# One stage for projection and routing in layer 2 of a four-layer transformer kernel

## The diff under test

The projection and the router of layer 2 become one stage, and its code is written out chunk by chunk. The router's logits and the sigmoid come first, and DVE's router operations stand between those of the four chunks. The bf16 parts get two buffers. The Q and K tiles of the first two attention steps are loaded inside the stage, between the stores of the chunks. The choice's one-hot tensor (`same`) is kept in `branchT` and the sigmoids in `val`; the five DVE operations that make the experts' normalised weights move to the start of the experts' stage. The transfers of the experts' weights are issued at the start of the attention's first half, and the mask is loaded in the new stage in place of the setup and cast at its end. The router of layer 0 loses only its branches for layer 2.

The diff, cut to its core:

```diff
-def project_qkv(nc, g, qk, Vp, Q, K, qscale):
+def project_and_route(nc, g, qk, Vp, Q, K, landed, r, experts, top, qscale, table):
 
 
 
     s = open_scope(nc, g)
     ps = g.ps
+    E, KC = experts, top
+    MOST = NT // P
+    TE = TILES * E
+    LOGITS, TRI, ONES, OWNER, VB = 2, 2, 3, 4, 4
...
-        parts = s.sb("parts", [P, 2, 3, CH], BF16)
+        parts = s.sb("parts", [P, 2, 2, 3, CH], BF16)
+        same = r.same
+        scaled = s.sb("scaled", [P, KC, TILES, E])
+        hot = scaled[:, 1]
...
         @block.sync
         def _(sp):
-            with sp.Fori(0, NCH) as c:
+            def store(c):
                 for j in range(2):
                     sp.wait_ge(lo_done, c * 2 + (j + 1))
-                    dst = qk[j].rearrange("s p n -> p s n")[:, :, bass.ds(c * CH, CH)]
-                    sp.dma_start(dst, parts[:, j, :, :]).then_inc(stored[j], 16)
+                    dst = qk[j].rearrange("s p n -> p s n")[:, :, c * CH:(c + 1) * CH]
+                    sp.dma_start(dst, parts[:, c % 2, j, :, :]).then_inc(stored[j][c % 2], 16)
+            sp.dma_start(mask[:], table).then_inc(maskl, 16)
+            store(0)
+            store(1)
+            sp.wait_ge(tiles_cleared, 4)
             for j in range(2):
-                sp.wait_ge(stored[j], 16 * NCH)
+                for e in range(2):
+                    sp.wait_ge(stored[j][e], 16)
+            stage_heads(sp, nc, qk, Q[0], K[0], 0, landed[0])
+            store(2)
+            stage_heads(sp, nc, qk, Q[1], K[1], 1, landed[1])
+            store(3)
+            for j in range(2):
+                for e in range(2):
+                    sp.wait_ge(stored[j][e], 16 * NCH // 2)
 
         @block.gpsimd
         def _(pool):
@@ -526,50 +578,155 @@
 
         @block.tensor
         def _(pe):
+            def chunk(c):
+                for j in range(2):
+                    if c:
+                        pe.wait_ge(wholed, (c - 1) * 2 + (j + 1))
+                    nc.tensor.matmul(ps[:, j, :], wqk[:, j, :], g.xnT[:, c * CH:(c + 1) * CH], start=True, stop=True).then_inc(product, 1)
             pe.wait_ge(g.const, CONSTANTS)
             for i in range(TILES):
-                mm = nc.tensor.matmul(ps[:, 4 + i // 4, (i % 4) * P:(i % 4 + 1) * P], g.xnT[:, i * P:(i + 1) * P], wv[:],
+                mm = nc.tensor.matmul(ps[:, LOGITS, i * E:(i + 1) * E], g.xnT[:, i * P:(i + 1) * P], wr[:], start=True, stop=True)
+            mm.then_inc(logits, 1)
+            chunk(0)
+            for i in range(TILES):
+                mm = nc.tensor.matmul(ps[:, VB + i // 4, (i % 4) * P:(i % 4 + 1) * P], g.xnT[:, i * P:(i + 1) * P], wv[:],
                                       start=True, stop=True)
                 if i % 4 == 3:
                     mm.then_inc(vproduct, 1)
-            with pe.Fori(0, NCH) as c:
-                for j in range(2):
-                    pe.wait_ge(wholed, c * 2 + j)
-                    nc.tensor.matmul(ps[:, j, :], wqk[:, j, :], g.xnT[:, bass.ds(c * CH, CH)],
-                                     start=True, stop=True).then_inc(product, 1)
+            chunk(1)
+            chunk(2)
+            pe.wait_ge(hotd, 1)
+            flat = hotb[:].rearrange("p i e -> p (i e)")
+            nc.tensor.matmul(ps[:, ONES, 0:TE], ones[:], flat, start=True, stop=True).then_inc(counted, 1)
+            nc.tensor.matmul(ps[:, TRI, 0:TE], tri[:], flat, start=True, stop=True).then_inc(counted, 1)
+            chunk(3)
+            pe.wait_ge(owned, 1)
+            pe.wait_ge(written, 1)
+            nc.tensor.matmul(ps[0:1, OWNER, 0:P], owner[:], g.ident[:], start=True, stop=True).then_inc(oturned, 1)
 
         @block.scalar
         def _(act):
-            with act.Fori(0, NCH) as c:
+            def chunk(c):
                 for j in range(2):
                     act.wait_ge(wholed, c * 2 + (j + 1))
-                    act.wait_ge(stored[j], c * 16)
-                    nc.scalar.copy(parts[:, j, 0, :], whole[:, j, :]).then_inc(hi_done, 1)
+                    if c >= 2:
+                        act.wait_ge(stored[j][c % 2], 16)
+                    nc.scalar.copy(parts[:, c % 2, j, 0, :], whole[:, j, :]).then_inc(hi_done, 1)
                 for j in range(2):
                     act.wait_ge(rest_done, c * 2 + (j + 1))
-                    nc.scalar.copy(parts[:, j, 1, :], rest[:, j, :]).then_inc(mid_done, 1)
+                    nc.scalar.copy(parts[:, c % 2, j, 1, :], rest[:, j, :]).then_inc(mid_done, 1)
+            act.wait_ge(copied, 1)
+            nc.scalar.activation(r.val[:], logit[:], ACT.Sigmoid).then_inc(sigmoid, 1)
+            for c in range(NCH):
+                chunk(c)
+            act.wait_ge(oturned, 1)
+            nc.scalar.copy(r.owner[:], ps[0:1, OWNER, 0:P]).then_inc(ocopied, 1)
+            act.wait_ge(ocopied, 1)
 
         @block.vector
         def _(dve):
-            dve.wait_ge(g.const, CONSTANTS)
-            nc.vector.tensor_copy(g.maskb[:], g.mask[:]).then_inc(maskd, 1)
-            for q in range(TILES // 4):
+            done = Count(ve)
+            def then(instruction):
+                done.inc(instruction)
+                done.wait(dve)
+            wide = lambda a: a[:, :, None].to_broadcast([P, TILES, E])
+            def values(q):
                 dve.wait_ge(vproduct, q + 1)
-                nc.vector.tensor_tensor(Vp[:, 4 * q:4 * q + 4, :], ps[:, 4 + q, :].rearrange("p (i n) -> p i n", n=P),
+                nc.vector.tensor_tensor(Vp[:, 4 * q:4 * q + 4, :], ps[:, VB + q, :].rearrange("p (i n) -> p i n", n=P),
                                         bv[:, None, :].to_broadcast([P, 4, P]), ALU.add).then_inc(written, 1)
-            with dve.Fori(0, NCH) as c:
+            def take(c):
                 for j in range(2):
                     dve.wait_ge(product, c * 2 + (j + 1))
-                    dve.wait_ge(lo_done, c * 2)
+                    if c:
+                        dve.wait_ge(lo_done, c * 2)
                     nc.vector.tensor_scalar(whole[:, j, :], ps[:, j, :], bias[:, j:j + 1], qscale if j == 0 else 1.0,
                                             ALU.add, ALU.mult).then_inc(wholed, 1)
+            def take_rest(c):
                 for j in range(2):
                     dve.wait_ge(hi_done, c * 2 + (j + 1))
-                    nc.vector.tensor_tensor(rest[:, j, :], whole[:, j, :], parts[:, j, 0, :], ALU.subtract).then_inc(rest_done, 1)
+                    nc.vector.tensor_tensor(rest[:, j, :], whole[:, j, :], parts[:, c % 2, j, 0, :], ALU.subtract).then_inc(rest_done, 1)
+            def take_last(c):
                 for j in range(2):
                     dve.wait_ge(mid_done, c * 2 + (j + 1))
-                    nc.vector.tensor_tensor(parts[:, j, 2, :], rest[:, j, :], parts[:, j, 1, :], ALU.subtract).then_inc(lo_done, 1)
+                    nc.vector.tensor_tensor(parts[:, c % 2, j, 2, :], rest[:, j, :], parts[:, c % 2, j, 1, :], ALU.subtract).then_inc(lo_done, 1)
+            def find(a, b):
+                for i in range(a, b):
+                    done.inc(nc.vector.max_index(idx8[:, i, :], top8[:, i, :], biased[:, i, :]))
+            def choose(a, b):
+                for k in range(a, b):
+                    done.inc(nc.vector.tensor_tensor(same[:, k], iota[:, None, 0:E].to_broadcast([P, TILES, E]), wide(idxf[:, :, k]), ALU.is_equal))
+            dve.wait_ge(g.const, CONSTANTS)
+            done.inc(nc.vector.memset(one[:], 1.0))
+            done.inc(nc.vector.tensor_scalar(number[:], token[:, 0:1], -float(DUMP), None, ALU.add))
+            done.inc(nc.vector.tensor_scalar(steps[:], iota[:, 0:MOST], float(P), None, ALU.mult))
+            dve.wait_ge(logits, 1)
+            nc.vector.tensor_copy(logit[:], ps[:, LOGITS, 0:TE].rearrange("p (i e) -> p i e", e=E)).then_inc(copied, 1)
+            take(0)
+            dve.wait_ge(sigmoid, 1)
+            then(nc.vector.tensor_tensor(biased[:], r.val[:], br[:, None, :].to_broadcast([P, TILES, E]), ALU.add))
+            for i in range(TILES):
+                done.inc(nc.vector.max(top8[:, i, :], biased[:, i, :]))
+            done.wait(dve)
+            take_rest(0)
+            find(0, TILES // 2)
+            take_last(0)
+            values(0)
+            values(1)
+            find(TILES // 2, TILES)
+            done.wait(dve)
+            values(2)
+            values(3)
+            take(1)
+            then(nc.vector.tensor_copy(idxf[:], idx8[:]))
+            choose(0, 2)
+            take_rest(1)
+            choose(2, KC)
+            done.wait(dve)
+            take_last(1)
+            take(2)
+            for k in range(1, KC - 1):
+                then(nc.vector.tensor_tensor(hot, hot if k > 1 else same[:, 0], same[:, k], ALU.add))
+            nc.vector.tensor_tensor(hotb[:], hot, same[:, KC - 1], ALU.add).then_inc(hotd, 1)
+            take_rest(2)
+            dve.wait_ge(counted, 1)
+            then(nc.vector.tensor_copy(tot[:], ps[:, ONES, 0:TE].rearrange("p (i e) -> p e i", e=E)))
 ```

(130 more changed lines are left out.)

## The program it belongs to

```python
def _L2_attn_ref(x, W_qkv, b_qkv, W_proj, b_proj):
    B, L, C, H = (8, 128, 128, 16)      # the shapes below are read from x
    Bb, Ll, Cc = x.shape                # 2, 1024, 128
    d = Cc // H
    q, k, v = jnp.split(x @ W_qkv + b_qkv, 3, axis=2)
    ...
    attn = jnp.einsum('bhid,bhjd->bhij', q, k) * scale
    attn = jnp.where(causal[None, None, :, :], attn, -jnp.inf)
    attn = jax.nn.softmax(attn, axis=2)
    y = jnp.einsum('bhij,bhjd->bhid', attn, v)
    ...
    return y @ W_proj + b_proj

def _L2_ffn_ref(hidden_states, gate_w, w1, w3, w2, e_bias):   # 32 experts, top 4, hidden 96
    scores = jax.nn.sigmoid((x @ gate_w.T).astype(jnp.float32))
    _, topk_ids = jax.lax.top_k(scores + e_bias[None, :], K)
    topk_w = jnp.take_along_axis(scores, topk_ids, axis=1)
    topk_w = topk_w / jnp.sum(topk_w, axis=1, keepdims=True)
    combine = jnp.zeros((T, E), jnp.float32).at[jnp.arange(T)[:, None], topk_ids].add(topk_w)
    a = jax.nn.silu(jnp.einsum('th,ehi->tei', x, w1)) * jnp.einsum('th,ehi->tei', x, w3) * combine[:, :, None]
    return jnp.einsum('tei,eih->th', a, w2)

xn = _layernorm(x, axis=-1)
x = x + _L2_attn_ref(xn, ...) + _L2_ffn_ref(xn, ...)
```

## Baseline

| | us |
|---|---|
| kernel before, median of 3 runs | 1802.97 (1801.43 to 1803.9) |
| profiled execution, its own time | 1803.92 |
| profiled execution, span of the trace | 1801.9 |
| busy PE / DVE / ACT / POOL over the span | 1300.7 / 1204.0 / 772.4 / 509.8 |
| projection stage, layer 2 (from 745.0 to 777.5) | 32.5 |
| router stage, layer 2 (777.5 to 814.0) | 36.5 |
| attention, first half (814.0 to 953.5) | 139.5 |

### Profiler output for the unedited kernel

How to read it: one execution, slowest core, us unless ns; L and a number is a source line. 1 busy time by engine, 2 the same in 40 slices (tenths; PEclk the granted TensorE clock), 3 DMA queues, 4 the chain that set the end, 5 groups by cost and what they waited for, 6 DMA issues and landing times. The chain is left out here.

```text
span 1801.9 us, 29654 instructions
## 1 busy us (share of the span) xinstructions
PE 1300.7 (72%) x9133; PEld 709.2 (39%) x9162; DVE 1204.0 (67%) x2860; ACT 772.4 (43%) x1818; POOL 509.8 (28%) x431
## 2 busy tenths in 40 slices
PE   2357881488666566527866987858999999998987
PEld 1135650335422222212216832224555555555433
DVE  4677878543599999767753567766666666666423
ACT  0015550022433232217862268825666666665232
POOL 0545558030366666304550025511000000000000
PEclk7569995599899899858988988979999999999999
DMA  5152101103522220161133513102010010100100
GB/s 183 57 184 81 30 24 39 31 25 122 183 81 70 70 80 26 35 175 44 51 70 107 148 50 71 33 12 67 15 28 21 23 27 12 28 21 20 42 0 23
DMA packets 105243, 108.48 MB, mean 60 GB/s; under 512 B 16007, under 2 KB 85159, under 8 KB 104423
## 3 DMA queue, kind: packets, MB, share of 16 engines
q1 hardware_dynamic: 97991, 92.76, 17.5%
q0 software_dynamic: 7168, 14.69, 2.8%
HBM read 67.42 MB, written 31.59 MB: 55 GB/s over the span
## 5 line engine op out<-in xcount | busy, mean ns | idle before, releaser
L741 DVE TENSOR_REDUCE negmax<-ps 128x1 f32<-128x1024 f32 (+7 forms) x256 | 184.1, 749 | 65.4 <-PE ps L664 37.6
L707 ACT ACTIVATE probs<-ps,negmax 128x1024 f32<-128x1024 f32 (+7 forms) x256 | 187.5, 739 | 41.4 <-DVE negmax L741 40.8
L1809 ACT ACTIVATE probs<-masked,negmax 128x256 f32<-128x256 f32 (+1 forms) x256 | 143.9, 562 | 135.4 <-DVE negmax L1875 130.2
L1386 POOL TENSOR_TENSOR drive<-du,b_spread 128x1024 f32<-128x1024 f32 x64 | 150.3, 2352 | 145.1 <-DMA b_spread<-b_rows 77.9
L1336 PE MATMUL ps<-read,ident 128*128 128x512 f32 x256 | 127.8, 622 | 48.9 <-DVE read L1412 48.9
L664 PE MATMUL ps<-Q,K 128*128 128x512 bf16 (+3 forms) x361 | 113.6, 371 | 50.6 <-ACT probs L707 41.8
L1408 DVE TENSOR_TENSOR_SCAN state<-ps,drive 128x1024 f32<-128x1024 f32 x64 | 146.3, 2286 | 5.5 <-POOL drive L1386 5.5
L1737 PE MATMUL ps<-ident,probs 128*128 128x128 f32 x640 | 121.2, 287 | 31.0 <-ACT farT L1817 30.5
L1371 ACT ACTIVATE ps<-delta,A 128x1024 f32<-128x1024 f32 x64 | 71.6, 1118 | 164.0 <-DVE state L1408 164.0
L804 POOL MEMSET combT<- 128x2048 bf16 x1 | 1.8, 1804 | 457.3 <-POOLq L1617 457.3
L1875 DVE CUSTOM_DVE_ANT_0 masked<-ps,mask 128x256 f32<-128x256 f32 (+1 forms) x256 | 121.9, 476 | 1.1 <-PE ps L1724 1.1
(11 more groups left out here) (321 smaller groups left out, 2790.3 us busy)
## 6 DMA issues: line engine op xcount, KB each, us to landing
b_spread<-b_rows SPq DMA_DIRECT2D x32, 512.0 KB, 3.7
dispatch<-zero_rows SPq DMA_DIRECT2D x17, 512.0 KB, 8.1
xb<-dispatch SPq DMA_DIRECT2D x34, 256.0 KB, 3.2
results<-yo SPq DMA_DIRECT2D x34, 256.0 KB, 2.4
w<-in_L_w SPq DMA_DIRECT2D x32, 256.0 KB, 3.6
VR<-V SPq DMA_DIRECT2D x256, 32.0 KB, 1.9
qk_parts<-parts SPq DMA_DIRECT2D x8, 384.0 KB, 2.8
Q<-qk_parts SPq DMA_DIRECT2D x48, 64.0 KB
```

Source lines behind the costliest of these rows:

```text
L707: nc.scalar.activation(probs[:, u % PR, jt * P:T], src, ACT.Exp, bias=negmax[:, u % PR:u % PR + 1], accum_out=total[:, u % PR:u % PR + 1]) ...
L741: nc.vector.tensor_reduce(negmax[:, u % PR:u % PR + 1], src, AX.X, ALU.max, negate=True).then_inc(mx, 1)
L1386: nc.gpsimd.tensor_tensor(drive[:, n % 2, k, :], t.du[:, k, b * T:(b + 1) * T], bsp[:, n % RING, :], ALU.mult).then_inc(drived, 1)
L1809: nc.scalar.activation(probs[qt % 2][h][:, 0:m], masked[h][:, 0:m], ACT.Exp, bias=negmax[:, u:u + 1], scale=-1.0, accum_out=total[:, u:u + ...
```

## Expected

DVE was taken to bound the joined stage: 42.5 us of work plus 3.7, 1.5, 2 and 0.8 make 50.5, saving 18.7. Less 1.3 and 0.5, net 16.9, rounded to 16.5: 1786.5 us, range 1780 to 1794.

## On the chip

Faster: a run takes 1.3% less time than it did.

The changed kernel took 1780.19 us (median of 4 runs, 1776.92 to 1787.44) against 1803.43 us for the kernel before (now the median of 4): ratio 0.9873, 95% interval 0.9835 to 0.9911. The medians are 23.2 us or 1.3% apart, and the interval reaches from 16 to 30 us. The profiled execution took 1778.03 us, with a span of 1776.2 us.

What follows compares the result with a forecast made beforehand.

Steps and rivals of the forecast that it cites:

- the allowance for idle time: In the joined stage, time added to DVE's 42.5 us: 3.7 us logit products, 1.5 gaps, 2 ACT waits, 0.8 leaving.
- DVE's own work bounds the joined stage: Joined projection and router stage: its length tends to DVE's work, 47.8 us, or 42.5 without the moved weights' operations.
- The stretch shrinks from 69.2 to 50.5 us: From the first V product to the attention's first product: 69.2 us before, 50.5 us forecast, 18.7 us saved.
- The gain comes because one chain's waits are filled with the other's work: In the joined stage, projection and router work fill each other's waits; 2 us of waits on ACT stay unfilled.
- Moving the weights' operations gives 5.3 us and costs 1.3 us: Five DVE operations, 5.3 us, leave the joined stage for the experts' stage, where they cost about 1.3 us net.
- Moving the experts' 4.5 MB of transfers into the attention costs about 0.5 us, and could cost 21: Attention's first half: 0.5 us allowed for contention; slower case, all four steps stretch 15% (21 us), about 1807 us; slower 0.04.

## Review

### Why the forecast of a gain was right, and why its reason was not

The forecast was 1786.5 us, 16.5 us faster, with a range of 1780 to 1794; measured were 1780.19 us and 23.2 us. The median is inside the range, at its edge, and two of the four runs lie below it (1776.92 and 1778.03). That the number came out is in part luck: the allowance for idle time could hold only because two waits of the old kernel had been taken out, which the forecast did not count, and the range would also have held one of them. With one of these put back alone (the second product of each chunk waits again until DVE has taken the first one out of PSUM, the matrix engine's output memory), the changed kernel took 1787.86 us, nearer to the forecast, although the stretch from the stage's first product to the attention's first was then 56.0 us and not the 50.5 forecast. Point by point:

- *DVE's own work bounds the joined stage.* Right. The projection and router stages, 32.5 and 36.5 us, became one of 48.3 us with DVE busy for 42.85 us of them; 42.5 had been forecast. With the 5.3 us of operations for the experts' weights put back into it, the stretch to the attention's first product grew from 48.5 to 54.1 us.
- *The stretch shrinks from 69.2 to 50.5 us.* It shrank to 48.5. The sum's allowance for time in which DVE is not busy was 8.0 us (3.7 for the logits, 1.5 for gaps, 2 for waits on ACT, 0.8 for leaving). Measured were 5.6 us, and the parts were different. The logits' products took 5.14 us, not 3.7, at a granted clock of 0.92 up to 745.0 and of 0.50 (1.2 GHz) behind it, but DVE idled for only 1.7 us of them, as one of its small operations lasted 3.4 us there. The first chunk's two products, in the sum at nothing, cost 2.1 us; gaps were 1.0 us, leaving 0.8, and the waits on ACT none.
- *The gain comes because one chain's waits are filled with the other's work.* This step failed. With DVE's work in sequence, all chunks first and the router behind them, inside the same single stage, the stretch was 50.5 us: the interleaving is worth 2.0 us of 20.7, and 1.2 of these are DVE operations that ran shorter (busy 42.85 us for 44.01), not waits. The waits that the forecast saw in the chunks, on the products and the stores, were not filled but removed.
- *Moving the weights' operations gives 5.3 us and costs 1.3 us.* Right: 5.6 us in the stage, and the experts' rows were copied 5.53 us after their stage began, for 4.15 before, which is 1.4 us. (The forecast's own numbers, 5.3 less the idle time from 953.61 to 957.76, give 1.1 and not 1.3.)
- *Moving the experts' 4.5 MB of transfers into the attention costs about 0.5 us, and could cost 21.* The 21 us did not come, and 0.5 us is too little to be seen: with this move alone the kernel before took 1.0003 (0.9986 to 1.002) of its time. The attention's first half took 125.3 us from its first product to the start of its last in the changed kernel and 125.0 before.

The main cause of the measured outcome is that DVE's idle time in the two stages went, from 21.2 to 5.5 us in the joined one, and by three things, not one: the chunks' waits, the join of the two blocks, and the interleaving. To this come the 5.6 us of the experts' weights moved out. The largest of the three was counted nowhere in the forecast, though the diff shows it: the second product of each chunk no longer waits until DVE has taken the first one, and the bf16 parts have two buffers. These two alone, in the kernel before with its two blocks, cut the stretch from 69.2 to 62.2 us and the time by 7 us (ratio 0.9967, 0.9947 to 0.9987), and a chunk from 5.9 and 6.5 to 4.27 us. The first alone cut the stretch by 2.4 us, as the wait for the store came out from under it; put back in the changed kernel, the product's wait cost 7.5 us of the stretch. The join itself, what is left between the 62.2 us of two blocks with these waits freed and the 50.5 us of one stage with DVE's work in sequence, less the weights' 5.6, is 6.1 us. In the two blocks with the waits freed DVE got no further with the router from 763.8 to 775.84, 12.0 us: 3.6 us to end one block and begin the next, 7.0 us for 32 logit products at a granted clock of 0.50 (1.2 GHz), after 8.3 us in which TensorE stood idle, and 1.4 us for the copy and the sigmoid. In the one stage with DVE's work in sequence this hole is gone, and 6 of its 12 us are paid elsewhere: the logits, made ahead, delay the first take (DVE's read of a chunk's product out of PSUM) by 2.2 us (6.9 us after the stage's start for 4.7), the way from the first take to the end of the chunks is 2.7 us longer (20.2 for 17.5), mostly V's additions, which in two blocks ran ahead of the first take, and in the router's chain come 0.7 us of waiting for TensorE's counts and the mask's cast. The account of the 20.7 us:

| part | us | how measured |
|---|---|---|
| chunks' waits | 7.0 | alone in the kernel before: 69.2 to 62.2 |
| join of the two blocks, logits ahead | 6.1 | the rest: 62.2 to 50.5, less 5.6; the traces' own sum is as above |
| weights' operations moved out | 5.6 | put back: 48.5 to 54.1 |
| interleaving on DVE | 2.0 | taken away: 48.5 to 50.5 |

The parts were each taken at one place and from one trace each; the product's wait, worth 2.4 us in one kernel and 7.5 in another, shows that they don't add up in any order. In a run that moved only the experts' transfers, the stretch was 1.8 us longer than in the kernel before because V's products ran at a granted clock of 0.55 for 1.00, so a part of 2 us is near what a trace can differ by. In the kernels compared for the interleaving this start differed by 0.1 us.

A rule of the Trainium skill bears on the largest part: in "Perfetto Trace Analysis", section "Matmuls", it wants independent groups of products to rotate through PSUM banks so that taking one out overlaps the next group's products. The trace agrees, and shows that banks alone don't do it. The kernel before had two banks, and its wait left DVE idle for 1.2 to 2.2 us ahead of the second take of each chunk.

What stays open: the account of the stretch, less the 1.4 us at the experts' rows, is 19.3 us, the medians are 23.2 us apart and the spans of the two traces 25.7. From the start of the last product of the attention's first half to the first row load of the experts it was 14.3, 14.5, 12.4 and 15.0 us in the four traces with two blocks, and 10.6, 13.0, 11.1 and 13.4 us in the four with one. In the kernel before 1.1 MB of transfers moved until 947, for some 11 us, and in the changed one for 8 us. The two groups overlap, no run took this stretch apart, and whether the changed kernel gains about 2 us here or its trace was a lucky one is not settled. The 2.6 us by which the changed kernel's trace came sooner to the stage look like scatter: the stage began between 741.5 and 745.1 with two blocks and between 742.5 and 747.0 with one.

### What to carry to other kernels

Before a stage is counted as bound by an engine's busy time, name the wait behind each of that engine's gaps in one turn of its loop, and ask of each whether the data need it: two semaphore values and a second buffer were worth more here, 7.0 us of the stretch, than the order of a hundred instructions, 2.0 us. Free such waits together, as the next one hides under the first (2.4 us for one, 7.0 for both). In a diff that moves code, read the waits and the buffers that changed on the way; they may be the larger change.

### What the runs showed of the hardware

Two small DVE operations with one input, from SBUF to SBUF, lasted as long as the GpSimd memset beside them. First the timeline of the kernel before, two memsets and the cast of the mask; then that of the changed kernel, a scaling of 16 numbers beside a memset and the cast where GpSimd had nothing to do:

```profile
745.09 7.04 POOL L524 MEMSET Q<- 128x4096 bf16 x2 [26.93 <-POOLq L138]
...
745.12 3.55 DVE L555 CAST maskb<-mask 128x128 bf16<-128x128 f32 x1 [1.01 <-PEq L138]
```

```profile
742.64 3.40 DVE L671 TENSOR_SCALAR steps<-iota 128x16 f32<-128x16 f32 x1
...
789.91 0.23 DVE L727 CAST maskb<-mask 128x128 bf16<-128x128 f32 x1
```

The cast took 3.55 us beside a memset (3.5 us each) and 0.23 us where GpSimd was idle, and a scaling of 16 numbers per partition 3.40 us, for 0.16 in the router stage of before. V's first addition, next in DVE's order behind the cast, lasted 2.38 us, to the cast's end, for 0.69 us later on. "SBUF — State Buffer" of the Trainium skill, section "Terms", says that the port pair of the two engines is locked for a whole instruction and that the loser waits it out; the trace agrees for these two operations. Others were not held up: a subtraction on one number per partition took 0.15 us beside the memset, as in the router stage of before, and the router's addition of two SBUF inputs 0.68 us beside one for 0.69 us without. The 3.4 us cost little here, since the logits' products ran until 747.7 and DVE waited 1.7 us more for them.
